# Product in one piece at every even step of two attention layers, with the copy, fold and mixing one step earlier

### What is the reference?

```python
# layer 0
Wh = h @ W
e = leaky_relu((Wh @ a[:64])[:, :, None] + (Wh @ a[64:])[:, None, :], 0.2)
attention = softmax(where(adj > 0, e, NEG_INF), axis=-1)
h_prime = elu(attention @ Wh + h @ W_res)
# layer 2, 4 heads
scores = leaky_relu(einsum('bhno,bhmo->bhnm', q, k) / 8, 0.2)
prop = softmax(scores + mask, axis=-1)
out = leaky_relu(mean(einsum('bhnm,bhmo->bhno', prop, v), axis=1), 0.2)
# after each layer
x = layernorm(x + layer(x))
```

### Which lines change?

At every even step from the third on, TensorE makes the product of the last two tiles in one piece, and none at odd steps. The copy of the product moves to the odd step behind it, one step earlier; so do the fold, the mixing that follows it, and the finishing operations beside the steps. On ScalarE the exponential of the next tile stands first in every step, in the last two too, and the copy of the product behind it.

```diff
--- before.py
+++ after.py
@@ -621,7 +621,7 @@
 
             r, found = row_of[layer], []
             for g in range(G - 1):
-                late = n - (r.steps - T + (g + 1) * GROUP + 3)
+                late = n - (r.steps - T + (g + 1) * GROUP + 2)
                 found += [(g, f) for f, step in enumerate(BESIDE[layer]) if step == late]
             return found
 
@@ -730,7 +730,7 @@
             def folds_at(self, n):
 
                 for g, (start, size) in enumerate(self.groups):
-                    if start + size + 2 == n:
+                    if start + size + 1 == n:
                         return g
                 return None
 
@@ -840,24 +840,23 @@
                         mm = pe.transpose(at[:, u * P:(u + 1) * P], r.slot(n)[:, j * P:(j + 1) * P], ident[:])
                     mm.then_inc(s.turned, 1)
 
-            def product(p, js):
-
-                pairs = [r.evac[n, c] for n in (2 * p, 2 * p + 1) for c in range(js[-1] // GROUP + 1)]
+            def product(p):
+
+                pairs = [r.evac[n, c] for n in (2 * p, 2 * p + 1) for c in range(r.chunks)]
                 for by_act, evacuated in ((False, s.evac_dve), (True, s.evac_act)):
                     counts = [count for by, count in pairs if by == by_act]
                     if counts:
                         pe.wait_ge(evacuated, max(counts))
                 if layer == NODES and p == 0:
                     pe.wait_ge(x_landed, 16)
-                if js[0] == 0 and p > 0:
+                if p > 0:
 
                     pe.wait_ge(s.prod_out, p)
-                for j in js:
+                for j in range(T):
                     half = j % 2 * D
                     mm = pe.matmul(ps[half:half + D, O0:O0 + 2 * P], nodes[layer][:, j, :], turned[:, p % 2, j, :],
                                    start=(j < 2), stop=(j >= T - 2))
-                if js[-1] == T - 1:
-                    mm.then_inc(s.product, 1)
+                mm.then_inc(s.product, 1)
 
             def fold(g):
 
@@ -891,16 +890,13 @@
                 next_query(n)
                 if r.folds_at(n) is not None:
                     fold(r.folds_at(n))
-                if n >= 2:
-                    product(n // 2 - 1, range(0, T // 2) if n % 2 == 0 else range(T // 2, T))
+                if n >= 2 and n % 2 == 0:
+                    product(n // 2 - 1)
                 if layer == NODES and 1 <= n <= HEADS:
                     mix_weights_tensor(pe, n - 1)
-            for half in range(2):
-                product(r.steps // 2 - 1, range(half * T // 2, (half + 1) * T // 2))
+            product(r.steps // 2 - 1)
             fold(len(r.groups) - 1)
 
-
-        LATE = 2
 
         def rows_scalar(act, layer):
             r, s = row_of[layer], row_sems[layer]
@@ -968,19 +964,11 @@
             bend(2 if heads else 3)
             for n in range(r.steps):
                 copy_query(n - 1)
-                early = heads and n < r.steps - LATE
-                if early:
-                    exp(n + 1)
-                if n % 2 == 0 and n >= 4:
-                    copy_product(n // 2 - 2)
-                if not heads:
-                    exp(n + 1)
+                exp(n + 1)
+                if n % 2 == 1 and n >= 3:
+                    copy_product((n - 3) // 2)
                 for c in r.by_act(n):
                     evacuate(n, c)
-                if heads and not early:
-                    exp(n + 1)
-                if n == r.steps - 1:
-                    copy_product(n // 2 - 1)
                 bend(n + (3 if heads else 4))
                 if layer == NODES and n == 5:
                     mix_weights_scalar(act)
```

### What does the profiler show before the change?

How to read it: one execution, slowest core, us unless ns; L and a number is a source line. 1 busy time by engine, 2 the same in 40 slices (tenths; PEclk the granted TensorE clock), 3 DMA queues, 4 the chain that set the end, 5 groups by cost and what they waited for, 6 DMA issues and landing times.

```text
span 739.0 us, 11535 instructions; the slowest of 8 cores (733.0 to 739.0 us)
## 1 busy us (share of the span) xinstructions
PE 644.7 (87%) x4556; PEld 463.3 (63%) x4556; DVE 566.0 (77%) x1015; ACT 571.6 (77%) x627; POOL 15.9 (2%) x29
## 2 busy tenths in 40 slices
PE   3614978787987999999999999999999999789995
PEld 3613756564434777777777777777777777554552
DVE  2640889678976888788888788788877885599994
ACT  3760999449985898788778887887877873899994
POOL 5001000000000000000000000000000000000000
PEclk9975999957999999999999999999999999799998
DMA  8993000000000000000000000000000000000001
GB/s 154 91 90 34 1 1 1 1 1 1 1 1 1 0 1 1 2 1 1 1 1 1 1 1 1 1 1 1 2 1 1 2 1 1 1 0 1 1 1 28
DMA packets 7061, 8.05 MB, mean 11 GB/s; under 512 B 4512, under 2 KB 4512, under 8 KB 6880
## 3 DMA queue, kind: packets, MB, share of 16 engines
q0 software_dynamic: 2304, 4.20, 6.6%
q1 hardware_dynamic: 4560, 2.66, 1.7%
q10 hardware_dynamic: 144, 0.46, 0.2%
HBM read 19.38 MB, written 0.52 MB: 27 GB/s over the span
## 4 chain that ended last, share of the span: by engine, by line
PE 53%; ACT 9%; DVE 7%; issue 2%; DVEq 0%
PE ps L857 16%; PE ps L840 16%; PE ps L820 8%; PE ps L821 7%; ACT probs L1207 2%; ACT probs L1210 2%; ACT probs_t L1214 2%; PE ps L870 2%; PE ps L1172 2%; DVE folded_in L1306 1%; DVE probs_t L1290 1%; DVE mixed L1306 1%; PE ps L337 1%; DVE probs L1018 1%; DVE probs_t L1018 1%
## 5 line engine op out<-in xcount | busy, mean ns | idle before, releaser
L1029 DVE COPY turned<-ps 128x512 f32<-128x512 f32 x224 | 147.2, 687 | 87.3 <-PE ps L840 86.6
L857 PE MATMUL ps<-turned,node_bufs 128*64 128x256 f32 x1280 | 157.2, 388 | 29.6 <-DMA node_bufs<-in_x 24.7
L857 PEld LDWEIGHTS ps<-turned,node_bufs 128*64 128x64 f32 x1280 | 87.2, 138 | 78.9 <-issue 44.1
L940 ACT ACTIVATE turned<-ps 128x512 f32<-128x512 f32 x96 | 56.1, 605 | 72.6 <-PE ps L840 72.6
L820 PE MATMUL ps<-feat_high,query 128*128 128x512 f32 x256 | 106.2, 415 | 0.9 <-DVE query L452 0.3
L821 PE MATMUL ps<-feat_low,query 128*128 128x512 f32 x256 | 100.4, 392 | 0.0
L840 PE MATMUL ps<-ident,probs_t 128*128 128x128 f32 x688 | 91.9, 280 | 2.0 <-ACT probs_t L932 1.3
L840 PEld LDWEIGHTS ps<-ident,probs_t 128*128 128x128 f32 x688 | 77.8, 143 | 22.1 <-ACT probs_t L932 8.3
L840 PE MATMUL ps<-ident,probs 128*128 128x128 f32 x592 | 79.2, 280 | 9.6 <-ACT probs L932 7.9
L932 ACT ACTIVATE probs_t<-probs_t 128x2048 f32<-128x2048 f32 x43 | 86.1, 2001 | 0.0
L840 PEld LDWEIGHTS ps<-ident,probs 128*128 128x128 f32 x592 | 67.1, 143 | 27.0 <-issue 11.5
(11 more groups left out here) (182 smaller groups left out, 928.0 us busy)
## 6 DMA issues: line engine op xcount, KB each, us to landing
mask<-in_adj POOLq DMA_DIRECT2D x16, 256.0 KB, 37.2
probs_t<-in_x_turned SPq DMA_DIRECT2D x1, 1024.0 KB, 12.0
node_bufs<-in_x SPq DMA_DIRECT2D x1, 512.0 KB, 62.9
out<-tmp_a SPq DMA_DIRECT2D x4, 128.0 KB, 2.1
kept_sb<-in_kept ACTq DMA_DIRECT2D x1, 454.0 KB, 3.8
tmp_a<-in_upper SPq DMA_DIRECT2D x1, 256.0 KB, 11.7
tmp_b<-in_lower SPq DMA_DIRECT2D x1, 161.0 KB, 4.9
tmp_b<-in_biases SPq DMA_DIRECT2D x1, 130.0 KB, 15.3
```

Of the source, the lines that this page charges most:

```text
L857: mm = pe.matmul(ps[half:half + D, O0:O0 + 2 * P], nodes[layer][:, j, :], turned[:, p % 2, j, :], start=(j < 2), stop=(j >= T - 2))
L940: act.activation(turned[:, p % 2, c * GROUP:(c + 1) * GROUP, n % 2 * P:(n % 2 + 1) * P], bank(r.at["turn", n, c]).rearrange("p (a b) -> p ...
L1029: dve.tensor_copy(turned[:, p % 2, c * GROUP:(c + 1) * GROUP, n % 2 * P:(n % 2 + 1) * P], bank(r.at["turn", n, c]).rearrange("p (a b) -> p ...
```

### What were the times without the change?

| | before |
|---|---|
| median of three runs | 739.96 us |
| the profiled execution's own time | 740.76 us |
| its span, slowest core | 739.0 us |
| spans of the 8 cores | 733.0 to 739.0 us |
| mean granted TensorE clock of the cores | 0.941 to 0.955 |
| busy: TensorE, VectorE, ScalarE | 644.7, 566.0, 571.6 us |
| chain that ended last: TensorE, ScalarE, VectorE | 53%, 9%, 7% |

### What did the forecast say?

The prediction took TensorE to bound the third layer, where the change mainly acts, and ScalarE to pace the first. It summed 740 - 8 - 2 + 18 + 8 + 3 = 759, said 757 us for overlapping waits, range 744 to 766.

### Faster or slower?

| | before | after |
|---|---|---|
| median | 739.83 us (738.73 to 740.05) | 763.06 us (761.18 to 763.93) |
| runs | 4 | 4 |
| spans of the 8 cores | 733.0 to 739.0 us | 757.3 to 762.1 us |
| busy on the slowest core: TensorE, VectorE, ScalarE | 644.7, 566.0, 571.6 us | 639.6, 563.7, 573.3 us |

What follows compares the result with a forecast made beforehand.

Steps and rivals of the forecast that it cites:

- the bound of the third layer: Third layer, about half the span: TensorE is the bound, 100.00 of 100 us busy, VectorE 80.96, ScalarE 80.17.
- the query's wait: Third layer, every fourth step, an odd one: TensorE waits about 1.5 us for the query's bank, twelve times, 18 us lost.
- the folds' wait: Third layer, folds moved to odd steps: their bank comes 0.8 to 1.4 us late, nine times, about 8 us lost.
- the gain of fewer changes between transposes and product: Third layer: one change of operand kind less saves about 0.25 us per pair of tiles, 31 pairs, 8 us gained.
- waits for the fourth copy in plain odd steps: Third layer, remaining nine odd steps: each waits about 0.3 us for the fourth copy, 3 us lost.
- the end of the third layer: End of the third layer: the last exponential no longer waits behind a ScalarE copy, 2 us gained.
- nothing in the first layer: First layer: ScalarE sets the pace, so no effect of the change was expected there.
- The strongest way to the other side: Long even steps: VectorE, no longer behind TensorE, frees banks in time; only 10 us gain left, 730 us; chance faster 0.12.
- overlap: Whole sum: some of the waits may overlap, so 757 us was said instead of 759.
- The rival: Query experiment: whole product bunches work, VectorE and ScalarE can't keep up; wait moves elsewhere, 758 us or more; no chance given.

### Why was the prediction right, and which terms were off?

The main cause of the measured loss, 739.83 to 763.06 us, is a bank wait in the third layer. Taking TensorE's half product out of the odd steps uncovered the latency of VectorE's release of the next head's query: twelve waits, 16.0 us of idle TensorE. Making that query one step earlier, ahead of the whole product, took the kernel from 763.06 to 744.14 us, 18.9 of the 23.2 us. Point by point:

- The prediction took TensorE as the bound of the third layer, since it was busy for 100.00 of 100 us there. Right. In the changed kernel the same 100 us hold 94.12 us of work, and with query and folds at even steps again 100.00.
- It put the query's wait at 1.5 us, twelve times, 18 us. Right: each wait is 1.33 us of idle TensorE, a pair of steps with a query takes 13.07 us, against 11.55 with the query at the even step, and the run gave 18.9 us. It was worked out by taking the half product out of the timeline while the chain on VectorE (second masking, then the query's rest) kept its times. That held to the hundredth: from the odd step's first transposes to the query's release it is 6.52 us before (406.72 to 413.24) and after (421.00 to 427.52), because VectorE starts its part of an odd step only when TensorE's first transposes end.
- It put the folds' wait at 0.8 to 1.4 us, nine times, 8 us. Right in kind, twice too large: moving them back to even steps gave 3.8 us, and the profile of the changed kernel has 4.0 us in nine waits for the weighing. Six of them, behind folds of eight tiles, are of 0.28 us; behind folds of four tiles they are 0.88, 1.28 and, for the last, 0.16 us. A fold of eight tiles, 16 matmuls, keeps TensorE going for 1.9 us of VectorE's delay, one of four tiles for 1.0 us. The timeline before gives nearly this when that work is counted: in the step that began at 399.36 us the fold ended and the half product began at 404.84, the third group without that half would want its bank 0.86 us later, at 405.70, and the weighing released it at 406.01, 0.3 us late. The 0.8 to 1.4 us do not come out of those times.
- It put the gain of fewer changes between transposes and product at 8 us, and waits for the fourth copy in plain odd steps at 3 us, 5 us of gain between them. Both terms were too large, and the errors cancel in part. It set the length of a whole product, 3.67 us, against twice the length of a half, 3.90. By the starts of what follows the whole takes 3.61 us (417.39 to 421.00) and two halves 3.76, so 0.15 us a pair, and a plain pair fell from 11.24 to 11.08 us. The waits for the fourth copy did not come: in the whole layer TensorE's transposes waited once, for 0.3 us, for a copy of VectorE, and so they did in the kernel before. With query and folds out of the way the third layer from its first to its last bend took 357.6 us against 361.1, and the kernel 736.57 against 739.09 us: a gain of 2.5 us, half of what was put.
- It put 2 us on the end of the third layer, where the last exponential no longer waits behind a copy. From that layer's last bend to the last copy of the product the time went from 20.3 to 19.9 us, 0.4 us, on every core.
- It expected nothing in the first layer, since ScalarE sets the pace there. This step failed. With the change in that layer alone the kernel took 744.25 us against 739.45, 4.8 us more. ScalarE does set the pace between 80 and 120 us (39.94 of 40 us busy, before and with the change), but not at the layer's end and behind it, and there TensorE's granted clock had changed. With the first layer as before it fell to 1.2 GHz on no core between 60 and 142 us, which is behind that layer's last product. With the layer changed it fell earlier on every core, and on seven of the eight again between 125 and 135 us, under the last transposes and products.
- Where the 4.8 us went, in the mean of the eight cores of the profiled run: 2.2 us between the last exponential's start and the last copy of the product, 2.1 us from the last exponential of the finishing to the second layer's first bend, and 1.1 us in the second layer, against 0.9 us that came back in the finishing. Of the 2.2 us only 0.3 are the order of the work, the last tile's transposes behind a whole product: so much was lost on the one core whose clock stayed full. The rest is the half clock. In the second layer two cores took 84.7 us instead of about 82, with two more times of 3.4 us at 1.2 GHz (196 to 215 us) that no core had before. The steps ahead of the last exponential came out 0.5 us longer, which is within what kernels with the same first layer differ by (0.8 us).
- For the 2.1 us the clock is shown only in part. The kernel before took 14.8 us for this stretch on the two cores with 3.9 us of it at 1.2 GHz, and 16.6 us on the others, with 10.2 us or more. With the change it was 17.1 us with 7.5 us at 1.2 GHz, 18.3 to 18.5 with 10.8 to 12.9. So a longer time at the lower clock goes with a longer stretch in both kernels, but the change adds to it; the finishing steps also fall otherwise among the preparing ones there, and the two were not told apart. Why the clock falls earlier is open as well.
- An experiment on the layer's first product did not isolate the loss: with that product halved again the kernel took 745.92 us, because ScalarE then waited for its second half.
- The strongest way to the other side, 730 us with the banks free in time, named the right condition. Met by moving query and folds rather than by a quicker VectorE, it gave 736.57 us.

The forecast of 757 us was 6 us short. Against its sum of 759 us, before 2 us were taken off for overlap, the runs add 5 us for the first layer, 4 us for gains that were smaller and 1 us for the query, and take off 4 us for the folds. That makes 765 us against 763.06 measured, so the parts, each measured to about 1 us, add up to within 2 us. That it came as near as 6 us is in part luck: the folds' term, 4 us too large, made up for a third of the 12 us that the other terms and the overlap left out.

The rival, that short odd steps are too short for VectorE and ScalarE whichever buffer is waited for, is out: with the query alone moved by one step, and the product still whole at even steps, the waits for it went from 16.0 us to none and no other grew.

The Trainium skill's page "Perfetto Trace Analysis", section "Optimization Strategy", says that the same gap repeating on the engine that should be saturated can mean that there is not enough SBUF or PSUM for the next tile. The trace agrees in that the gap of 1.3 us, repeated twelve times, was a wait for a PSUM bank. But the number of banks was not what had to change: the same three were enough as soon as their order suited the releases.

The Trainium skill's page "PSUM — Partial Sum Buffer", section "Engine vs sequencer instructions", says that TensorE's matmuls start and complete in program order. The trace agrees: at the query's wait the scores of the step ahead stood behind the third transpose group, and none of them started in the 1.33 us; the first came at 427.99, behind the group of 427.57.

### What carries over to other kernels?

When work is taken out from between two uses of a small ring of buffers, walk the ring: for each kind of entry, compare the time at which the next user now wants the buffer with the end of the chain that frees it. An engine that is always busy may owe this to a filler that hides a rare entry's latency, and here a rare entry, one in seventeen, cost more than seven times what the regrouping gained. A grouped or coarser piece of work belongs behind the entry with the slowest release. And a stage whose limit is another engine is not safe from a regrouping of TensorE's work: look at the granted clock, core by core, in the stages before and behind it, before a loss is put down to the order of the work. Here the order cost 0.3 us at the end of the first layer, and half clock up to 2.9 us more.

### What was not expected of the hardware?

- Joining two halves of 1.95 us (16 passes each, 1.88 us to the start of what follows) gives one piece of 3.67 us (3.61 us to the start of what follows), and a plain pair of steps gained only 0.16 us of its 11.24.
- With all eight cores at work TensorE's granted clock was 1.00 from 260 to 560 us on the slowest core, with the engine busy 94 to 100% of the time, both before and after.
- The first layer's lower clock: on average over 100 to 140 us it was 1.00 before and 0.90 with the change in that layer alone, although TensorE's work is the same. Its busy share there was 84% and 81%. The clock has two levels in all traces of this case, 1.00 and 0.50. On one core it fell at 127.3 us, as TensorE began to work at 127.41 after 0.89 us of nothing, and before that 1.50 us of nothing up to 125.41; another core of the same run had the same 0.89 us up to 127.62 and kept 1.00. What decides between them no run here shows.
- Several us on a core can hang on this. In that run it was 32.0 us from the first layer's last exponential to the second layer's first bend on the core whose clock was full up to the layer's last copy of the product, 34.6 to 34.9 us on the cores with 3.4 us at half clock ahead of that copy, and 36.3 us with 6.4 us. Before it was 30.3 to 32.1 us.
